# High and low halves of gathered rows side by side in one 512-column product, in a graph and mixture-of-experts layer on one core

### What is the reference?

```python
xn = _layernorm(x)                        # x: 12500 nodes x 256
msg = xn[src] * edge_weight[:, None]      # 200,000 edges, sorted by dst, 8 relations
h = segment_sum(msg, etype * N + dst) / max(cnt, 1)
gnn = einsum('rnc,rco->no', h, weight) + xn @ root + bias
x = x + gnn + linear_attention(xn)        # 8 heads, elu + 1 features
f = _layernorm(x)
p = softmax(relu(f @ router_w1 + b1) @ router_w2 + b2)    # 6 experts, best 2 kept
x = x + sum over the best two of weight * expert_mlp(f)   # three 256 x 256 layers each
```

### What was edited?

All portions are split. High and low part of a row stand side by side in one tile (`halves`) and go as one product of 512 columns into a sum of 512 columns per tile of nodes, whose two halves are added when the sum is read. The four sums then take four banks, and four are left for the rest. The product with `root` is laid out likewise. The ring has 4 slots instead of 6, and a slot is free when its low parts are made. The experts' last biases go through one float32r product over 96 rows (three groups of 32: high, low and remainder) instead of a float32 one over 6.

```diff
-SLOTS, BUFS = 6, 2
+SLOTS, BUFS = 4, 2
+GROWS, GH = 96, 32
...
-PLAIN = 4
-AHEAD_W3 = {0: (3,), 1: (4,), 2: (5, 6), 3: (7, 8), 4: (9, 10), 5: (11,)}
-SPLIT_AT = {0: (4,), 1: (5, 6), 2: (7, 8), 3: (9, 10), 4: (11,)}
+AHEAD_W3 = {0: (2,), 1: (3, 4), 2: (5, 6), 3: (7, 8), 4: (9, 10), 5: (11,)}
+SPLIT_AT = {0: (3, 4), 1: (5, 6), 2: (7, 8), 3: (9, 10), 4: (11, PARTS), 5: (PARTS + 1,)}
...
+            halves = sbuf(pc, "halves", [P, BUFS, PT, 2, C], F32R)
...
-            acc = psum(pc, "acc", (P, SUB * C))
-            NBANK = 6
+            acc = psum(pc, "acc", (P, SUB * 2 * C))
+            acc_parts = acc[:, :].rearrange("p (t h c) -> p t h c", t=SUB, h=2)
+            NBANK = 4
...
                 def portion(n, p):
...
-                    pool.wait_ge(portion_used, portions_before(n, p) - SLOTS + 1)
+                    if nth_portion(n, p) >= SLOTS:
+                        pool.wait_ge(lo_ready, nth_portion(n, p) - SLOTS + 1)
...
-                        last = act.activation(row_hi[:, p % BUFS, q, :], ring[:, p % SLOTS, q, :],
+                        last = act.activation(halves[:, p % BUFS, q, 0, :], ring[:, p % SLOTS, q, :],
                                               ACT.Copy, scale=tab[:, n % 2, t, k, 2:3])
...
-                        last = dve.tensor_scalar(sel[:, p % BUFS, q, :], iota_w[:, :], rel_w[:, n % 2, t, k:k + 1],
-                                                 tab[:, n % 2, t, k, 2:3], ALU.is_equal, ALU.mult)
...
-                        last = dve.scalar_tensor_tensor(out=row_lo[:, p % SLOTS, q, :], in0=ring[:, p % SLOTS, q, :],
+                        last = dve.scalar_tensor_tensor(out=halves[:, p % BUFS, q, 1, :], in0=ring[:, p % SLOTS, q, :],
                                                         scalar=tab[:, n % 2, t, k, 2:3],
-                                                        in1=row_hi[:, p % BUFS, q, :].bitcast(F32),
+                                                        in1=halves[:, p % BUFS, q, 0, :].bitcast(F32),
                                                         op0=ALU.mult, op1=ALU.subtract)
...
-                        dve.tensor_tensor(x1[:, 2 * h:2 * h + 2, :], acc[:, 2 * h * C:2 * (h + 1) * C].rearrange("p (t c) -> p t c", t=2),
-                                          x1[:, 2 * h:2 * h + 2, :], ALU.add).then_inc(x1_done, 1)
+                        two = slice(2 * h, 2 * h + 2)
+                        dve.tensor_tensor(x1[:, two, :], acc_parts[:, two, 0, :], x1[:, two, :], ALU.add)
+                        dve.drain()
+                        dve.tensor_tensor(x1[:, two, :], acc_parts[:, two, 1, :], x1[:, two, :], ALU.add).then_inc(x1_done, 1)
...
-                        last = in_parts(sums(t), lambda k: xc[:, 0, k, nodes], lambda k: xc[:, 1, k, nodes],
-                                        lambda k: wqr_hi[:, 1, k, :], lambda k: wqr_lo[:, 1, k, :], more=True, begin=t % 2 == 0)
+                        for k in range(KC):
+                            pe.matmul(sums(t), xc[:, 0, k, nodes], wqr[:, :, 1, k, :], start=(k == 0), stop=False,
+                                      skip_group_check=True)
+                            last = pe.matmul(sums(t)[:, 0:C], xc[:, 1, k, nodes], wqr[:, 0, 1, k, :], start=False, stop=False,
+                                             skip_group_check=True)
...
-                    if p < PLAIN:
-                        pe.wait_ge(sel_ready, plain_before(n, p) + 1)
-                        pe.wait_ge(rows_in[p % SLOTS], 16 * gathers(n, p))
-                        for q, (t, k) in enumerate(tiles_of_portion(p)):
-                            last = pe.matmul(sums(t), sel[:, p % BUFS, q, :], ring[:, p % SLOTS, q, :], start=False, stop=False,
-                                             skip_group_check=True)
-                    else:
-                        pe.wait_ge(lo_ready, split_before(n, p) + 1)
-                        for q, (t, k) in enumerate(tiles_of_portion(p)):
-                            for half in (row_hi[:, p % BUFS, q, :], row_lo[:, p % SLOTS, q, :]):
-                                last = pe.matmul(sums(t), hot_r[:, p % BUFS, q, :], half, start=False, stop=False,
-                                                 skip_group_check=True)
+                    pe.wait_ge(lo_ready, nth_portion(n, p) + 1)
+                    for q, (t, k) in enumerate(tiles_of_portion(p)):
+                        last = pe.matmul(sums(t), hot_r[:, p % BUFS, q, :], halves[:, p % BUFS, q, :, :], start=False, stop=False,
+                                         skip_group_check=True)
                     last.then_inc(portion_used, 1)
...
                     if more:
                         queries(i, plan)
                         root(i, plan)
-                        aggregate(i + 1, 0)
                     turn(i, plan)
                     if more:
-                        aggregate(i + 1, 1)
+                        aggregate(i + 1, 0)
...
-                                                     gate_t[0:EXPERTS, t * NT:(t + 1) * NT], b3_sb[:, :],
+                                                     gate_t[:, t * NT:(t + 1) * NT], b3_sb[:, :],
```

More of the change, by code:

```diff
@@ L879, in gps_layer @@
             xc = sbuf(pc, "xc", [P, 2, KC, NS], F32R)
-            wqr_hi = sbuf(pc, "wqr_hi", [P, 2, KC, C], F32R)
-            wqr_lo = sbuf(pc, "wqr_lo", [P, 2, KC, C], F32R)
+            wqr = sbuf(pc, "wqr", [P, 2, 2, KC, C], F32R)
             rw2_sb = sbuf(pc, "rw2_sb", [P, EXPERTS])
             rb2_sb = sbuf(pc, "rb2_sb", [P, EXPERTS])
-            b3_sb = sbuf(pc, "b3_sb", [EXPERTS, C])
+            b3_raw = sbuf(pc, "b3_raw", [GROWS, C])
+            b3_sb = sbuf(pc, "b3_sb", [GROWS, C], F32R)
             with ExitStack() as px:
@@ L925, in gps_layer @@
             gate = sbuf(pc, "gate", [P, SUB, 8])
-            gate_t = rq[0:8, 1, :]
+            gate3 = sbuf(pc, "gate3", [P, SUB, GROWS], F32R)
+            gate_t = sbuf(pc, "gate_t", [GROWS, NS], F32R)
             with ExitStack() as px:
-                ring = sbuf(px, "ring", [P, SLOTS, PT, C])
                 xring = sbuf(px, "xring", [P, C])
-            row_lo = sbuf(pc, "row_lo", [P, SLOTS, PT, C], F32R)
             xlo = sbuf(pc, "xlo", [P, C], F32R)
-            sel = sbuf(pc, "sel", [P, BUFS, PT, NT])
+            ring = sbuf(pc, "ring", [P, SLOTS, PT, C])
+            halves = sbuf(pc, "halves", [P, BUFS, PT, 2, C], F32R)
             hot_r = sbuf(pc, "hot_r", [P, BUFS, PT, NT], F32R)
-            row_hi = sbuf(pc, "row_hi", [P, BUFS, PT, C], F32R)
             tab = sbuf(pc, "tab", [P, 2, SUB, RANGE, 3])
@@ L951, in gps_layer @@
             x1 = sbuf(pc, "x1", [P, SUB, C])
-            acc = psum(pc, "acc", (P, SUB * C))
-            NBANK = 6
+            acc = psum(pc, "acc", (P, SUB * 2 * C))
+            acc_parts = acc[:, :].rearrange("p (t h c) -> p t h c", t=SUB, h=2)
+            NBANK = 4
             bank = [psum(pc, f"bank{i}") for i in range(NBANK)]
             def sums(t):
-                return acc[:, t * C:(t + 1) * C]
+                return acc[:, 2 * t * C:2 * (t + 1) * C]
             q_items = [("q", m, "dve") for m in range(KC)]
@@ L1013, in gps_layer @@
             w_in = [sem(f"w{i}_in") for i in range(3)]
+            b3_zero, b3_hi_set = (sem(n) for n in ("b3_zero", "b3_hi_set"))
             wqr_in, wqr_hi_set, wqr_split = (sem(n) for n in ("wqr_in", "wqr_hi_set", "wqr_split"))
@@ L1017, in gps_layer @@
                 sem(n) for n in ("key_proj", "key_z", "key_e", "key_f", "key_sum", "kv_set"))
-            KEY_SUM, KEY_BANK = 2, 3
+            KEY_SUM, KEY_BANK = 2, 0
             w_hi_set, w_split_c, small_c = (sem(n) for n in ("ew_hi_set", "ew_split", "small_c"))
-            sel_ready, hi_ready, lo_ready, portion_used = (
-                sem(n) for n in ("sel_ready", "hi_ready", "lo_ready", "portion_used"))
+            hi_ready, lo_ready, portion_used = (sem(n) for n in ("hi_ready", "lo_ready", "portion_used"))
             tab_in = [sem(f"tab_in{i}") for i in range(2)]
@@ L1040, in parts, with nth_portion, halves_free @@
                 return PARTS if n < SUPER - 1 else LAST_T * len(SIZES)
+            def nth_portion(n, p):
+                return PARTS * n + p
             def portions_before(n, p):
[L1044 to L1049, removed]
+                return nth_portion(n, p) + BUFS
+            def halves_free(eng, n, p):
+                if nth_portion(n, p) >= BUFS:
                     eng.wait_ge(portion_used, portions_before(n, p - BUFS) + 1)
[L1051 to L1058, removed]
             def tiles_of_portion(p):
@@ L1221, in high @@
                 def high(n, p):
-                    if p >= parts(n):
+                    n, p = n + p // PARTS, p % PARTS
+                    if n >= SUPER or p >= parts(n):
                         return
@@ L1225, in high @@
                     act.wait_ge(rows_in[p % SLOTS], 16 * gathers(n, p))
-                    tables_free(act, n, p)
```

(99 more changed lines are left out.)

3 lines of the change are left out of this document (removed).

### Where does the old version spend its time?

One profiled execution on the slowest core, in us unless ns is written; L12 is line 12 of the kernel. 1 busy time (PEld: TensorE's weight loads), 2 busy tenths in 40 slices (PEclk: granted clock), 3 DMA queues, 4 the chain that ended last, 5 costly groups with the idle time before them and its releaser, 6 DMA issues.

```text
span 3094.3 us, 47383 instructions
## 1 busy us (share of the span) xinstructions
PE 2981.3 (96%) x16807; PEld 2601.5 (84%) x16808; DVE 2187.3 (71%) x5304; ACT 1795.3 (58%) x3421; POOL 1728.0 (56%) x1696
## 2 busy tenths in 40 slices
PE   5999999997889999999999999999999999999998
PEld 4888888776679888888888888888888888888887
DVE  3479756422568877777787777778777777877775
ACT  3555555553356666566666656656665666665655
POOL 1000000001767777777777777777777777777760
PEclk8999999998989999999999999999999999999999
DMA  6676555555634344444434444443444444344430
GB/s 232 254 266 230 211 198 220 215 193 214 235 117 126 106 126 128 131 127 121 127 112 119 128 131 130 122 126 113 119 128 130 128 122 127 111 122 127 133 88 10
DMA packets 179834, 456.67 MB, mean 148 GB/s; under 512 B 46604, under 2 KB 104918, under 8 KB 159405
## 3 DMA queue, kind: packets, MB, share of 16 engines
q0 software_dynamic: 80352, 219.14, 24.5%
q1 hardware_dynamic: 97074, 232.64, 20.7%
q10 hardware_dynamic: 2172, 1.85, 0.2%
HBM read 296.01 MB, written 158.29 MB: 147 GB/s over the span
## 4 chain that ended last, share of the span: by engine, by line
POOL 34%; PE 27%; issue 11%; DVE 2%; ACT 1%; DMA 1%; SPq 0%; DVEq 0%; ACTq 0%; POOLq 0%
POOL ring L1171 34%; PE bank L1668 16%; PE acc L1725 3%; PE acc L1731 3%; PE acc L1740 1%; PE acc L1668 1%; DVE row_lo L1404 1%; ACT row_hi L1228 1%; PE bank L1815 0%; PE bank L1695 0%; DMA xk<-xt_tab 0%; DVE zv L1576 0%; PE bank L1830 0%; PE bank L1714 0%; ACT ew_hi L1308 0%
## 5 line engine op out<-in xcount | busy, mean ns | idle before, releaser
L1171 POOL DMA_INDIRECT ring<-y_tab,tab x1666 | 1713.5, 1029 | 535.1 <-issue 504.3
L1241 ACT ACTIVATE h_hi<-bank,bias_t 128x512 fp32r<-128x512 f32 (+1 forms) x600 | 407.6, 679 | 335.5 <-PE bank L1668 303.6
L1507 DVE TENSOR_TENSOR h_lo<-bank,h_hi 128x512 fp32r<-128x512 f32 (+1 forms) x600 | 387.7, 676 | 263.9 <-ACT bank L1242 261.7
L792 PE MATMUL yb<-wr_hi,xhl 128*128 128x512 f32 x1568 | 510.9, 399 | 32.2 <-ACT yst L353 26.0
L1228 ACT ACTIVATE row_hi<-ring,tab 128x256 fp32r<-128x256 f32 x1091 | 451.3, 498 | 74.4 <-issue 62.1
L1404 DVE SCALAR_TENSOR_TENSOR row_lo<-ring,tab,row_hi 128x256 fp32r<-128x256 f32 x1091 | 448.1, 478 | 45.3 <-ACT row_hi L1228 45.3
L353 ACT ACTIVATE yst<-yb 128x512 f32<-128x512 f32 x392 | 230.5, 595 | 320.9 <-PE yb L792 283.5
L1242 ACT ACTIVATE bank<-bank,bias_t 128x512 f32<-128x512 f32 (+1 forms) x600 | 386.9, 645 | 0.0
L792 PEld LDWEIGHTS yb<-wr_hi,xhl 128*128 128x128 f32 x1568 | 296.3, 189 | 104.6 <-ACT yst L353 26.9
L1668 PE MATMUL bank<-ew_hi,h_hi 128*128 128x256 f32 x1176 | 346.3, 294 | 2.0 <-DVE h_lo L1507 1.9
L1668 PE MATMUL bank<-ew_lo,h_hi 128*128 128x256 f32 x1176 | 331.4, 282 | 0.0
(11 more groups left out here) (274 smaller groups left out, 5843.9 us busy)
## 6 DMA issues: line engine op xcount, KB each, us to landing
y_tab<-yst SPq DMA_DIRECT2D x97, 1024.0 KB, 3.9
ring<-y_tab,tab POOLq DMA_INDIRECT x1666, 2.8
xt_tab<-xhl SPq DMA_DIRECT2D x25, 1024.0 KB, 3.9
xc<-xt_tab SPq DMA_DIRECT2D x25, 1024.0 KB, 5.1
x<-x_tab SPq DMA_DIRECT2D x49, 256.0 KB, 3.1
xs<-in_x SPq DMA_DIRECT2D x24, 512.0 KB, 6.0
x_tab<-xs SPq DMA_DIRECT2D x24, 512.0 KB, 5.0
out<-y SPq DMA_DIRECT2D x24, 512.0 KB
```

What stands on the lines that cost most here:

```text
L792: last = pe.matmul(out_ap, a, b, start=(i == 0), stop=(i == len(parts) - 1))
L1171: pool.indirect_dma_start(out=out_ap, out_offset=None, in_=y_tab[:, :], in_offset=bass.IndirectOffsetOnAxis(ap=idx_ap, axis=0)).then_inc(s ...
L1241: act.activation(dest[:, m, 0:W], b[:, 0:W], ACT.Relu, bias=bias)
L1507: gone(dve.tensor_tensor(lo_[:, m, 0:W], bank[plan[kind, (e, m)][0]][:, 0:W], hi[:, m, 0:W].bitcast(F32), ALU.subtract))
```

### How fast was the old version?

| | |
|---|---|
| time, median of 3 | 3104.15 us (3099.42 to 3104.67) |
| profiled execution | 3095.8 us, span 3094.3 us |
| TensorE (PE) busy, whole span | 2981.3 us (96%) |
| 1120 to 3094 us: PE / VectorE (DVE) / ScalarE (ACT) / GpSimd (POOL) busy | 1948.38 / 1529.27 / 1212.04 / 1450.16 of 1974 us |
| chain that ended last, by engine | POOL 34%, PE 27%, issue 11% |

### What did the forecast say?

The prediction took GpSimd's gathers to bound the loop, so TensorE's saving there becomes waiting; some 5 us gained after the last gather may be lost at the start. It expected 3102 us, between 3050 and 3170.

### Did it help?

New time over old: 1.0399, so slower.

The changed kernel takes 3225.06 us (median of 8 runs) against 3102.42 us, a ratio of 1.0399 with a 95% interval of 1.0384 to 1.0414: 123 us slower. The profiled execution took 3228.73 us, with a span of 3227.2 us.

A forecast was written before the change was run, and what follows sets the result against it.

The forecast's parts named there:

- Which engine sets the pace: Second phase, 1200 to 2900 us: GpSimd's 1276 gathers, busy 1312.3 us plus 388.8 us idle in front, fill all 1700 us.
- TensorE's saving: Inside the loop: unsplit tiles get about 5.5 us cheaper a group, biases perhaps 1 us; the 6.5 us turn into waiting.
- "The change leaves their number and size alone", so 1.33 us for each gather: Gathers in the loop: number and size unchanged, 1.33 us each, 90.7 us for the 68 of a group.
- late low parts: In the loop, with four ring slots, four banks and VectorE near 87%: gathers of a fifth portion wait some 2.5 us.
- VectorE's added work fits under the gathers: In the loop: VectorE gets some 8 us more of a group's 90.7 us, 77% filled before, still under the gathers.
- The start would take back as much as the end gains: Last 96 us shorten by some 5 us; the start, where gathers wait 23.8 us for slots, may lose as much.
- The way to a slower kernel: Late low parts make each fifth portion's gather wait some 2.5 us in 24 groups, ending at 3165 us; slower overall: 0.38.

### Why was the prediction wrong?

**Which engine sets the pace: right.** The prediction took GpSimd's gathers, not TensorE, as the limit of the loop. Before, busy time and issue of 1276 gathers filled all of 1200 to 2900 us; after, those of 1217 gathers did, with 2.1 us of waits for a ring slot. TensorE's saving bought nothing there: in that stretch its busy time fell from 1684.79 to 1548.91 us and the kernel got slower. In the profile's chain of work that ended last, GpSimd's share went from 34% to 48% and TensorE's from 27% to 5%.

**"The change leaves their number and size alone", so 1.33 us for each gather: this step failed.** The number and size of the gathers stayed, but not the time of one: the mean went from 1029 to 1090 ns, 102.1 us over 1666 gathers, out of 132.9 us by which the profiled spans differ. This is the main cause of the slowdown. The change added, in every full group, 23 low parts (the subtraction that leaves the low half of a gathered row) and 4 instructions that write one-hot matrices; both kinds run on VectorE and read two tensors from SBUF, and many gathers that start beside such an instruction are held up: 170.3 of the 178.3 us that gathers took over 0.945 us between 1200 and 2880 us lay beside these two kinds, against 102.6 of 109.4 us before. Instructions of the same two operations with one of the inputs in PSUM cost 1.1 us in all beside 299 gathers of the changed kernel.

With the low parts made from one SBUF tensor, which leaves out the subtraction, and VectorE kept as busy as in the changed kernel by a further instruction in each portion, the kernel took 3140.93 us instead of 3225.06, and its gathers were busy 1721.3 us instead of 1815.6. So neither VectorE's load as such nor late low parts made most of the loss. The edit changes the operation along with the number of inputs; that the second SBUF input is what matters rests on the instructions with a PSUM input in the same traces. One SBUF input is not free either: beside the low parts of that run, 340 gathers still took 32.6 us over 0.945 us, where 349 took 108.0 us in the changed kernel. Nor does every instruction with two hold up gathers as much: 8 needless ones a group, put into the kernel before, cost 9.0 us beside 55 gathers, which is not explained. With the one-hot matrices changed too, gathers were busy 1672.4 us, but waited 110.0 us for ring slots, and the time stayed at 3134.16 us.

The Trainium skill, "SBUF — State Buffer", section "Who interferes with whom", says that VectorE's second input comes through a read interface shared with GpSimd, so that an instruction with two SBUF inputs contends with a GpSimd instruction that reads SBUF. The trace agrees, with a gather of 2.85 us beside a run of six low parts of 2.46 us, and gathers read their row numbers from SBUF; but not every one is held up: of 349 gathers that started beside low parts in the changed kernel, 182 took more than 0.995 us.

**VectorE's added work fits under the gathers: right, but with little to spare.** VectorE's share between 1200 and 2900 us went from 78% to 83% (1332.99 to 1408.44 us), and gathers did not wait for low parts there. Some 8 us more in each group break this: with the one-hot matrices made by 68 short instructions instead of 12 long ones the kernel took 3315.89 us, and the gathers waited 177.6 us for slots. The gathers' slowing helped: with both kinds of instruction made from one SBUF tensor and VectorE's time kept, the gathers, held up less, waited 51.8 us for slots in the same stretch.

**The start would take back as much as the end gains, some 5 us each: wrong on both.** Waits for ring slots, nearly all of them before 1000 us, rose from 24.4 to 51.8 us. The end after the last gather got longer, from 95.8 to 102.5 us, though the profile shows no more products of TensorE in it (542 records against 561); its mean granted clock there was 0.93 against 0.97, but what sets the end was not tested.

**The way to a slower kernel was named with the wrong mechanism.** The prediction's was a wait of 2.5 us in each group for a free ring slot, 3165 us in all. Such waits are 2.1 us in 1700 us of the loop. The loss came while no wait showed: a busy engine whose instructions had become longer.

What stays open: the 43 us by which the kernel with changed low parts and an equally busy VectorE is still above the kernel before. By the profiles, whose spans differ by 40.8 us, slot waits are 32.6 us of it (57.0 against 24.4 us), the gathers' own busy time 7.8 us and the end after the last gather 4.9 us; of the split between four slots, four banks and the order of the portions nothing was tried.

### What carries over to other kernels?

When the engine that sets the pace is saturated, compare the mean of its instructions with their median before calling its rate fixed: 1029 ns against 946 ns already held the effect that the change made larger. Sort the long ones by what ran beside them on the engine with which they may share a path, and count what a change adds of that, even if it is off the path. On a kernel whose gathers come from GpSimd, moving work from TensorE to VectorE instructions with two SBUF tensors can lengthen the gathers, and with them the kernel, whatever TensorE saves.

### What did the runs show of the hardware that was not expected?

A gather that stalls shows no wait in the profile: the stall is inside its busy time, and the idle time ahead of it is the usual 0.30 us of issue. How long a gather is held varies: a run of six low parts back to back held one for 1.9 us over its usual time, to the run's end, and another, which also started beside the run's second instruction, for 0.29 us. Of the 182 gathers held up beside low parts in the changed kernel, 65 ended some 0.82 us after the last instruction of the run and 105 as long after an earlier one; which of them are let in early, and why 167 were not held up at all, stays open.

TensorE, with less to do, also ran at the lower clock in places. At one of them in the changed kernel it sat idle 2.36 us and then 1.33 us shortly before two portions of rows were added up, and those 12 products took 4.59 us:

```profile
1515.72 0.50 PE L1672 MATMUL bank<-ft_hi,ew_hi 128*128 128x512 f32 x1 [2.36 <-DVE y L1552]
...
1518.69 1.95 PE L1702 MATMUL bank<-ksum_h,qf 128*128 128x4 f32 x16 [1.33 <-DVE h_lo L1512]
1520.50 4.59 PE L1730 MATMUL acc<-halves,hot_r 128*128 128x512 f32 x12
```

```profile
1519.00:1521.00 2.00, 2.00 (x17) 1.96 (x17) 1.66 (x5) 0.00 (x0) 1.54 (x2) 1.00 0.36 99
1521.00:1523.00 2.00, 2.00 (x6) 1.58 (x6) 1.07 (x3) 0.00 (x0) 1.59 (x2) 0.52 0.36 109
1523.00:1525.00 2.00, 2.00 (x7) 1.46 (x7) 0.77 (x1) 0.00 (x0) 1.50 (x2) 0.63 0.24 70
1525.00:1530.00 5.00, 5.00 (x39) 4.61 (x37) 2.69 (x7) 4.44 (x11) 3.78 (x5) 1.00 0.36 105
```

These are busy times in short stretches, with the granted clock in the third column from the end: it was near half, the level of 1.2 GHz, for about 3 us, and full again by 1525 us. Between 1200 and 2900 us the mean granted clock went from 0.99 to 0.96. TensorE didn't set the pace, so this cost the kernel nothing that the runs show.
